# Attention with score tiles of 512 queries in three PSUM banks and a fourth shared bank

### What is the reference?

```python
B, T, D = 2, 2048, 576          # x: (B, T, D); 16 heads of 36; HID = 4 * D
ada = silu(t_emb) @ w_ada + b_ada           # six shifts, scales and gates
x = x + gate_a * _attn(_modulate(_ln(x), shift_a, scale_a), w_qkv, b_qkv, w_proj, b_proj)
h = _modulate(_ln(x), shift_f, scale_f)
x = x + gate_f * (gelu(h @ w_fc1 + b_fc1) @ w_fc2 + b_fc2)
U, _ = qr(P)                                # P: (576, 64)
R = expm(A(cond))                           # A skew, 64 x 64
x_rot = x + ((x @ U) @ R - x @ U) @ U.T
# _attn, per batch and head:
scores = einsum('bhnd,bhmd->bhnm', q, k) * HD ** (-0.5)
out = einsum('bhnm,bhmd->bhnd', softmax(scores), v)
```

### What was edited?

The eight PSUM banks are dealt out anew. The scores get three tiles of one bank (512 queries) in place of two tiles of two banks, and each half slot has its own matmul, its own exponential and its own semaphore step. The shared banks become four. The order inside a group changes with a table, `BETWEEN`, that says how many shared-bank items go ahead of each half. The scratch tiles of the small basis computation before and after the loop move to other banks.

```diff
-SHARED = 3
+SHARED = 4
+SCORES = 3
+HALVES = 2 * SLOTS
+HALVES_OF_BLOCK = 2 * KT
+BETWEEN = (0, 2, 0, 2, 0, 1, 1, 1)
...
-        sc = [psum(f"scoresT{i}", [P, QB]) for i in range(2)]
+        sc = [psum(f"scoresT{i}", [P, 512]) for i in range(SCORES)]
...
-                    act.wait_ge(sc_done, i + 1)
-                    if i >= RING:
-                        act.wait_ge(av_done, i - RING + 1)
-                    act.activation(pr[i % RING][:, :], sc[i % 2][:, :], ACT.Exp, scale=SCALE).then_inc(exp_done, 1)
+                    for x in range(2):
+                        act.wait_ge(sc_done, 2 * i + x + 1)
+                        if x == 0 and i >= RING:
+                            act.wait_ge(av_done, i - RING + 1)
+                        act.activation(pr[i % RING][:, x * 512:(x + 1) * 512], sc[(2 * i + x) % SCORES][:, :], ACT.Exp,
+                                       scale=SCALE).then_inc(exp_done, 1)
...
-            def scores(n, s):
-                i, u = n * SLOTS + s, n % STACKS
-                if s == 0:
+            def half_scores(n, y):
+                i, u = n * HALVES + y, n % STACKS
+                if y == 0:
                     pe.wait_ge(row_in[u], 32 * (n // STACKS + 1))
-                if i >= 2:
-                    pe.wait_ge(exp_done, i - 1)
-                qb, m = s // KT, s % KT
-                for x in range(2):
-                    last = pe.matmul(sc[i % 2][:, x * 512:(x + 1) * 512], k[u][0:STK + 2, m * P:(m + 1) * P],
-                                     q[u][0:STK + 2, qb * QB + x * 512:qb * QB + (x + 1) * 512], start=True, stop=True)
-                last.then_inc(sc_done, 1)
+                if i >= SCORES:
+                    pe.wait_ge(exp_done, i - SCORES + 1)
+                m, x = y // 2 % KT, y // HALVES_OF_BLOCK * 2 + y % 2
+                pe.matmul(sc[i % SCORES][:, :], k[u][0:STK + 2, m * P:(m + 1) * P],
+                          q[u][0:STK + 2, x * 512:(x + 1) * 512], start=True, stop=True).then_inc(sc_done, 1)
...
-                    pe.wait_ge(exp_done, i + 1)
+                    pe.wait_ge(exp_done, 2 * i + 2)
...
-                for x in range(GROUPS[p]):
-                    for _ in range(1 + (x > 1)):
+                for x in range(2 * GROUPS[p]):
+                    for _ in range(BETWEEN[x]):
                         if items:
                             through_bank(*items.pop(0))
-                    scores(n, STARTS[p] + x)
+                    half_scores(n, 2 * STARTS[p] + x)
                 for item in items:
                     through_bank(*item)
...
-            halves = pA[0:RD, :].rearrange("p (a b) -> p a b", a=2)[:, :, 0:HALF]
...
-            dve.tensor_copy(U1T[:, :].rearrange("p (a b) -> p a b", a=2), halves).then_inc(basis_ready, 1)
+            for h in range(2):
+                last = dve.tensor_copy(U1T[:, h * HALF:(h + 1) * HALF], pA[h][0:RD, 0:HALF])
+            last.then_inc(basis_ready, 1)
```

More of the change, by code:

```diff
@@ L783, in attention @@
         pivot = sb("lu_pivot", [1, 3])
-        pA, pB, pC = sc[0], av, shared[SHARED - 1]
+        pA, pB, pC = shared[0:2], av, shared[2]
         basis_mm, basis_ready, basis_chain, d_ready, sqrt_ready, lrow_ready, lu_chain = (
@@ L794, in load_stacks @@
                 if n >= STACKS:
-                    sp.wait_ge(sc_done, (n - STACKS + 1) * SLOTS)
+                    sp.wait_ge(sc_done, (n - STACKS + 1) * HALVES)
                 for dst, parts in ((q[u], ("q_hi", "q_hi", "q_lo")), (k[u], ("k_hi", "k_lo", "k_hi"))):
@@ L910, in _ @@
             for h in range(2):
-                last = pe.matmul(pA[0:RD, h * 512:h * 512 + HALF], ST[:, :], UT[:, h * HALF:(h + 1) * HALF], start=True, stop=True)
+                last = pe.matmul(pA[h][0:RD, 0:HALF], ST[:, :], UT[:, h * HALF:(h + 1) * HALF], start=True, stop=True)
             last.then_inc(basis_mm, 1)
@@ L922, in _ @@
             for h in range(2):
-                last = pe.matmul(pA[0:RD, h * 512:h * 512 + HALF], KTm[:, :], U1T[:, h * HALF:(h + 1) * HALF], start=True, stop=True)
+                last = pe.matmul(pA[h][0:RD, 0:HALF], KTm[:, :], U1T[:, h * HALF:(h + 1) * HALF], start=True, stop=True)
             last.then_inc(basis_mm, 1)
@@ L1018, in _ @@
                 for c in range(KC):
-                    last = pe.matmul(sc[1][0:rows(c), b * 512 + c * RD:b * 512 + (c + 1) * RD], UT[:, c * P:c * P + rows(c)],
+                    last = pe.matmul(sc[1 + b][0:rows(c), c * RD:(c + 1) * RD], UT[:, c * P:c * P + rows(c)],
                                      E[:, 0, b, :], start=True, stop=True)
@@ L1052, in _ @@
             dve.wait_ge(basis_mm, 7)
-            dve.tensor_copy(UT[:, 0:D].rearrange("p (a b) -> p a b", a=2), halves).then_inc(basis_ready, 1)
+            for h in range(2):
+                last = dve.tensor_copy(UT[:, h * HALF:(h + 1) * HALF], pA[h][0:RD, 0:HALF])
+            last.then_inc(basis_ready, 1)
             dve.wait_ge(basis_mm, 8)
@@ L1150, in _ @@
                 dve.memset(URI[r:P, b, KC - 1, :], 0.0)
-                dve.tensor_copy(URI[:, b, 0:KC - 1, :].rearrange("p a b -> p (a b)"), sc[1][:, b * 512:b * 512 + full])
-                dve.tensor_copy(URI[0:r, b, KC - 1, :], sc[1][0:r, b * 512 + full:b * 512 + full + RD])
+                dve.tensor_copy(URI[:, b, 0:KC - 1, :].rearrange("p a b -> p (a b)"), sc[1 + b][:, 0:full])
+                dve.tensor_copy(URI[0:r, b, KC - 1, :], sc[1 + b][0:r, full:full + RD])
 def load_parts(eng, dst_hi, dst_lo, hi, lo, sem):
```

### What did one profiled run look like?

One profiled execution on the slowest core, in us unless ns is written; L12 is line 12 of the kernel. 1 busy time (PEld: TensorE's weight loads), 2 busy tenths in 40 slices (PEclk: granted clock), 3 DMA queues, 4 the chain that ended last, 5 costly groups with the idle time before them and its releaser, 6 DMA issues. The chain is left out here.

```text
span 4209.4 us, 45415 instructions
## 1 busy us (share of the span) xinstructions
PE 4025.3 (96%) x16606; PEld 2384.5 (57%) x16606; DVE 2086.9 (50%) x4269; ACT 1345.9 (32%) x1588; POOL 108.3 (3%) x113
## 2 busy tenths in 40 slices
PE   5899989999999999999999999979969999999998
PEld 2566654454444444444444444436757777777775
DVE  4444438666666666666666666615521122211221
ACT  0111112444444444444444444434410111111111
POOL 0000000000000000000000000000000000000000
PEclk8899997999999999999999999989989999999998
DMA  5232231212112121121212212035553343433332
GB/s 160 82 112 92 81 110 45 62 44 59 37 45 61 42 61 36 47 61 42 62 27 55 59 44 62 4 120 190 196 194 120 114 125 90 125 125 125 95 108 68
DMA packets 237229, 356.29 MB, mean 85 GB/s; under 512 B 117747, under 2 KB 127987, under 8 KB 223382
## 3 DMA queue, kind: packets, MB, share of 16 engines
q1 hardware_dynamic: 236814, 354.24, 28.4%
q10 hardware_dynamic: 264, 0.05, 0.0%
HBM read 243.50 MB, written 109.89 MB: 84 GB/s over the span
## 5 line engine op out<-in xcount | busy, mean ns | idle before, releaser
L1082 DVE TENSOR_REDUCE max_parts<-shared 128x1 f32<-128x512 f32 x2048 | 1311.1, 686 | 605.7 <-PE shared L957 600.6
L890 ACT ACTIVATE probs<-scoresT 128x1024 f32<-128x1024 f32 x1024 | 982.0, 1023 | 931.3 <-PE scoresT L936 931.3
L949 PE MATMUL av<-probs,v_stat 128*64 128x512 f32 x4096 | 949.3, 600 | 0.0
L957 PE MATMUL shared<-k_stack,q_stack 108*128 108x512 f32 x2048 | 783.5, 436 | 2.4 <-DVE basis_step L1070 1.9
L936 PE MATMUL scoresT<-q_stack,k_stack 110*128 110x512 f32 x2048 | 680.8, 414 | 8.3 <-ACT probs L890 8.3
L957 PEld LDWEIGHTS shared<-k_stack,q_stack 108*128 108x128 f32 x2048 | 392.7, 192 | 405.5 <-issue 248.3
L949 PEld LDWEIGHTS av<-probs,v_stat 128*64 128x64 f32 x4096 | 265.7, 136 | 468.5 <-issue 421.2
L1749 DVE CAST hid_hi<-hid 128x512 fp32r<-128x512 f32 x144 | 61.5, 427 | 844.4 <-ACT hid L1607 844.4
L936 PEld LDWEIGHTS scoresT<-q_stack,k_stack 110*128 110x128 f32 x2048 | 359.4, 190 | 189.3 <-ACT probs L890 132.4
L1722 PE MATMUL acc<-hid_hi,w_ring 128*128 128x512 f32 x1296 | 428.4, 402 | 1.3 <-DMA w_ring<-w_lo_scratch 1.2
L1607 ACT ACTIVATE hid<-hid_ps,b_fc 128x512 f32<-128x512 f32 x144 | 99.1, 688 | 906.7 <-PE hid_ps L1659 906.7
(11 more groups left out here) (240 smaller groups left out, 2725.8 us busy)
## 6 DMA issues: line engine op xcount, KB each, us to landing
w_ring<-w_hi_scratch SPq DMA_DIRECT2D x144, 288.0 KB, 2.6
w_ring<-w_lo_scratch SPq DMA_DIRECT2D x144, 256.0 KB, 3.3
q_stack<-q_hi_scratch SPq DMA_DIRECT2D x64, 288.0 KB
k_stack<-k_hi_scratch SPq DMA_DIRECT2D x64, 288.0 KB
x_blk<-in_x SPq DMA_DIRECT2D x9, 1152.0 KB, 6.7
w_part<-in_L_cond_w_fc SPq DMA_DIRECT2D x32, 324.0 KB, 4.4
w_hi_scratch<-w_part_hi SPq DMA_DIRECT2D x32, 324.0 KB, 5.2
w_lo_scratch<-w_part_lo SPq DMA_DIRECT2D x32, 324.0 KB, 5.1
```

The costliest lines, as they stand in the source:

```text
L890: act.activation(pr[i % RING][:, :], sc[i % 2][:, :], ACT.Exp, scale=SCALE).then_inc(exp_done, 1)
L949: last = pe.matmul(av[x * VW:(x + 1) * VW, :], vst[n % 2][:, m, :], pr[i % RING][:, x * 512:(x + 1) * 512], start=(m == 0), stop=(m == KT ...
L957: pe.matmul(bk[:, :], q[u][0:STK, qt * P:(qt + 1) * P], k[u][0:STK, kc * MAXW:(kc + 1) * MAXW], start=True, stop=True).then_inc(use_done, 1)
L1082: dve.tensor_reduce(mxp[:, qt, kc:kc + 1], bk[:, :], op=ALU.max, axis=AX.X).then_inc(use_free, 1)
```

### What were the times without the change?

| | before |
|---|---|
| median of 3 runs | 4208.93 us (4204.07 to 4209.95) |
| the profiled execution's own time | 4211.17 us |
| its span | 4209.4 us |
| TensorE matmul busy (PE) | 4025.3 us, 96% |
| TensorE weight loads (PEld) | 2384.5 us, 57% |
| VectorE (DVE) | 2086.9 us, 50% |
| ScalarE (ACT) | 1345.9 us, 32% |
| mean granted clock of TensorE | 0.973 of full speed |

### Faster or slower?

Change in run time: -2.4%.

The changed kernel takes 4110.42 us (median of 4 runs, 4102.83 to 4115.51) against 4208.06 us (4 runs, 4204.07 to 4209.95): a ratio of 0.9764, 95% interval 0.9746 to 0.9782. That is 97.6 us less.

A forecast was written before the change was run, and what follows sets the result against it. It took TensorE, never idle in the loop, to be held up by weight loads waiting for ScalarE and VectorE. Its terms, 45 + 33, made about 78 us less, 4131 us; it predicted 4130 us, range 4080 to 4190.

The forecast's parts named there:

- TensorE reads busy, but its weight loads stop for VectorE and ScalarE: In the loop over 32 heads, loads stop 114.8 us for ScalarE and 48.6 us for VectorE in the profiled window.
- The fourth bank removes nearly all of the wait for VectorE, 45 us: At a group's last maxima, the maximum four places back is done when its bank is wanted; 45 us booked, transposes included.
- The wait for ScalarE only shrinks, from 0.39 to 0.26 us in a three-slot group, 33 us: Score loads: fourth half finds its bank free, fifth and sixth wait about 0.13 us each; 33 us over eight groups, 32 heads.
- A half exponential takes 0.6 us: On ScalarE, 512 columns take 0.6 us, taken from a 512-wide copy of 0.598 us, against 0.96 us for a whole one.
- Four-slot groups gain little from the shorter wait for ScalarE: In groups of four slots, the seventh and eighth halves wait too, so little is gained; no size given.
- Two terms that add: For the whole kernel, 45 us from VectorE's wait plus 33 us from ScalarE's wait, about 78 us less.
- The way to the other side, a half exponential of 0.75 us that runs three small banks dry: In the loop, four-slot groups wait 1.1 us, three-slot groups 0.55 us, giving 4235 us; chance of slower 0.09.
- 192 us of old waits: Upper bound on what the whole kernel before loses to weight loads waiting for ScalarE and VectorE, since loads overlap matmuls.

### Why the prediction came out right, and which term was too small

The main cause: the fourth shared bank ended TensorE's wait for VectorE's reductions, and on it an order of the matmuls could pay that also ended what the wait for ScalarE cost. A head fell from 66.37 to 63.19 us, and 31 periods of 3.18 us are 98.6 us, against 97.6 us measured for the whole kernel. Without the fourth bank, with half tiles, half exponentials and the new order all kept, the kernel took 4206.3 us against 4208.3: no gain at all. The steps of the prediction follow; a group in them is one of the ten of a head, the scores of three or four slots with the maxima between them, then V matmuls.

- *TensorE reads busy, but its weight loads stop for VectorE and ScalarE.* Right that time is lost there: the same 1600 us held 6915 matmul records in place of 6586, at the same granted clock of 1.00. The stops for VectorE went. Those for ScalarE are still in the trace, 115.1 us of idle loads against 92.6 us before, but they cost next to nothing now.
- *The fourth bank removes nearly all of the wait for VectorE, 45 us.* Right. With reductions of half the width in the kernel before, a head fell by 1.57 us, 48.7 us in 31 periods, which is what that wait cost. The same edit in the changed kernel moved a head by 0.04 us only. The 45 us had no working of their own, so that the size came so close is partly luck.
- *The wait for ScalarE only shrinks, from 0.39 to 0.26 us in a three-slot group, 33 us.* This term was mis-sized: it was worth about 50 us. With half reductions in both kernels, so that neither waits for VectorE, a head is 1.65 us shorter on the new banks in the new order, 51 us in 31 periods. The step that was off took idle time of the loads for lost time. The old wait of 0.39 us cost a three-slot group 0.18 us (3.46 against 3.28 us). The new waits of 0.19 us cost next to nothing, since the matmuls run on at 0.24 us each. Both waits were put too high, so that their difference of 0.13 us came near 0.18 us is partly luck.
- *A half exponential takes 0.6 us.* That is the length of one alone (610 ns in the trace), but it was set beside the 0.96 us that a whole one takes in a row of three, and in a row they overlap: six halves took 3.26 us, 0.54 us each. The Trainium skill, on the page "ScalarE: Activation LUTs", section "Step-by-step: what each stage is for", gives 0.833 ns an element for every function; this trace has (1023 - 610) / 512 = 0.81 ns from the whole to the half exponential, so it agrees.
- *Four-slot groups gain little from the shorter wait for ScalarE.* Too low: one took 4.16 us between its first load and its V matmuls in the kernel before with half reductions and 4.04 us in the changed kernel, 0.12 us less, against 0.18 us in the three-slot group.
- *Two terms that add.* The sum hid that they depend on each other. The new order on the old banks made the kernel 66 us slower (4273.7 us), the new banks in the old order gave 22.6 us (4185.7 us), and together they gave 97.6. A fourth score tile in place of the fourth shared bank took ScalarE from the releasers of the score loads and gained 0.13%, since the wait for VectorE grew from 44.9 to 162.0 us of idle loads in the same window.
- *The way to the other side, a half exponential of 0.75 us that runs three small banks dry.* It did not come: 0.54 us. Its mechanism is there: with two halves back to back the fourth half waits 0.42 us for the first exponential. Its price was not worked out cleanly: 0.55 us in eight groups and 1.1 us in two make 211 us in 32 heads, which against 192 us of old waits gives about 4228 us and not 4235.

One thing stays open. No run had the new order on the old banks with VectorE's wait out of the way, so how much of the ScalarE term is owed to the order and how much to half tiles and half exponentials is not shown.

### What carries over to other kernels?

When two consumers feed on one TensorE stream, ask for each how many items it may fall behind before the producer stops, by its number of banks and its pace against the producer's. Give the spare bank to the consumer whose chain is longer than the group's matmuls: here VectorE, seven items of 0.61 us, 4.28 us against 3.28 us. Shorten the other one's items so that it can do with less (six half exponentials took 3.26 us), and only then choose the order. Idle time ahead of a weight load is not yet lost time: here 0.39 us of it cost 0.18 us and 0.19 us next to nothing, so check the spacing of the matmuls' starts before booking it.

### What did the runs show of the hardware?

In the opening, where each matmul's load waits for a reduction (0.31 us each, between 645 and 652 us), the granted clock stood at 0.50 (1.2 of 2.4 GHz); with half reductions, and 57 matmuls in the same 20 us in place of 35, it was 1.00. The windows of the kernel before and then of its variant with half reductions:

```profile
640.00:660.00 20.00, 20.00 (x35) 9.61 (x34) 20.00 (x34) 0.00 (x0) 2.29 (x2) 0.50 0.59 150
```

```profile
640.00:660.00 20.00, 19.02 (x57) 10.35 (x56) 19.86 (x61) 0.00 (x0) 4.78 (x2) 1.00 0.45 121
```

PE reads as nearly full in both (20.00 and 19.02 us). VectorE, busy for 20.00 and 19.86 of 20 us, sets the pace, so the low clock goes with TensorE waiting and is not what makes the opening long. Halving a reduction's columns took it from 686 to 421 ns, which makes about 1.0 ns a column and a fixed part of some 0.16 us, estimated from the two lengths; halving an exponential's took it from 1023 to 610 ns, which makes a fixed part of some 0.2 us by the same estimate.
